# A new order in the one list of steps that seven pipeline stages follow on every engine

**Profiler page.** One profiled execution on the slowest core, in us unless ns is written; L12 is line 12 of the kernel. 1 busy time (PEld: TensorE's weight loads), 2 busy tenths in 40 slices (PEclk: granted clock), 3 DMA queues, 4 the chain that ended last, 5 costly groups with the idle time before them and its releaser, 6 DMA issues.

```text
span 9443.1 us, 143221 instructions
## 1 busy us (share of the span) xinstructions
PE 6764.1 (72%) x42008; PEld 6022.9 (64%) x42008; DVE 6539.3 (69%) x22984; ACT 2631.8 (28%) x7114; POOL 6014.1 (64%) x6344
## 2 busy tenths in 40 slices
PE   4777777767777777677777776777777767777775
PEld 3666666666666666666666666666666666666665
DVE  5767767776677677776776776767767767676674
ACT  3222222222222222222222222222232222222320
POOL 2666666666666666666666666666666666666666
PEclk7656656666666666666666665666666666666666
DMA  1111111111111111111111111111111111111111
GB/s 41 48 49 45 48 48 46 49 46 46 50 46 46 49 46 50 46 46 49 46 46 50 46 49 45 46 50 46 45 50 46 50 46 46 49 46 45 51 44 48
DMA packets 233706, 444.10 MB, mean 47 GB/s; under 512 B 118976, under 2 KB 131264, under 8 KB 232640
## 3 DMA queue, kind: packets, MB, share of 16 engines
q0 software_dynamic: 202752, 415.64, 16.0%
q1 hardware_dynamic: 22784, 16.10, 0.8%
q10 hardware_dynamic: 7296, 1.85, 0.1%
HBM read 431.33 MB, written 1.85 MB: 46 GB/s over the span
## 4 chain that ended last, share of the span: by engine, by line
PE 39%; DVE 34%; issue 16%; ACT 7%; POOL 2%; DVEq 1%; DMA 0%; ACTq 0%; POOLq 0%; SPq 0%
PE head_bank L1068 14%; PE row_bank L1068 7%; PE text_bank L1068 6%; PE wide_bank L1068 6%; DVE state L564 5%; PE mix_bank L1068 3%; DVE state L726 3%; DVE state L722 3%; DVE dense_w L803 2%; POOL G L426 2%; ACT L905 2%; ACT hid L905 2%; PE hidden_bank L1068 2%; DVE state L789 1%; DVE pos L693 1%
## 5 line engine op out<-in xcount | busy, mean ns | idle before, releaser
L426 POOL DMA_INDIRECT G<-table,rows x6336 | 6004.5, 948 | 3385.0 <-issue 1903.2
L1068 PE MATMUL head_bank<-spread,G 128*128 128x128 f32 x12672 | 1838.2, 308 | 45.9 <-DMA G<-table,rows 45.9
L1068 PEld LDWEIGHTS head_bank<-spread,G 128*128 128x128 f32 x12672 | 1754.1, 223 | 58.9 <-issue 58.9
L803 DVE SCALAR_TENSOR_TENSOR dense_w<-row_bank,e1T 128x226 f32<-128x226 f32 x1024 | 398.6, 389 | 666.5 <-PE row_bank L1068 666.3
L1068 PE MATMUL row_bank<-bc_parts,own_row 128*128 128x113 bf16 x4096 | 535.4, 295 | 419.6 <-DVE state L574 394.0
L1068 PEld LDWEIGHTS row_bank<-bc_parts,own_row 128*128 128x128 bf16 x4096 | 375.8, 138 | 564.9 <-DVE state L574 486.1
L590 DVE TENSOR_TENSOR state<-state,row_bank 128x452 f32<-128x452 f32 x512 | 302.1, 621 | 583.9 <-PE row_bank L1068 583.9
L1068 PE MATMUL text_bank<-hid,wide 128*128 128x77 f32 x2048 | 455.1, 392 | 312.6 <-ACT hid L905 312.6
L1068 PEld LDWEIGHTS text_bank<-hid,wide 128*128 128x128 f32 x2048 | 405.5, 294 | 363.3 <-ACT hid L905 363.1
L1068 PE MATMUL hidden_bank<-hn,wide 128*128 128x77 f32 x2048 | 440.6, 385 | 244.1 <-DVE hn L500 244.1
L1068 PEld LDWEIGHTS hidden_bank<-hn,wide 128*128 128x128 f32 x2048 | 408.8, 296 | 281.7 <-DVE hn L500 264.7
(11 more groups left out here) (230 smaller groups left out, 13578.3 us busy)
## 6 DMA issues: line engine op xcount, KB each, us to landing
G<-table,rows POOLq DMA_INDIRECT x6336, 2.5
xin<-patches SPq DMA_DIRECT2D x64, 108.0 KB, 2.3
wide<-wide_w SPq DMA_DIRECT2D x1, 3761.0 KB, 13.0
tok_i<-tokens SPq DMA_DIRECT2D x64, 38.5 KB, 3.2
dense_tab<-table SPq DMA_DIRECT2D x2, 1024.0 KB, 21.4
fused<-res ACTq DMA_DIRECT2D x64, 28.2 KB
slim<-slim_w SPq DMA_DIRECT2D x1, 528.5 KB, 15.1
```

What stands on the lines that cost most here:

```text
L426: g.indirect_dma_start(out=G[:, j, :], out_offset=None, in_=table, in_offset=bass.IndirectOffsetOnAxis(ap=rows[:, p, t:t + 1], axis=0)).th ...
L803: v.scalar_tensor_tensor(out=part, in0=both[:, 0], scalar=float(TOP), in1=e1T[:, :].unsqueeze(1).to_broadcast([128, UNIT, T]), op0=ALU.is_ ...
L1068: return t.matmul(o, lhsT, rhs, start=start, stop=stop)
```

**Old kernel.**

| | before |
|---|---|
| median of 3 runs | 9447.3 us (9442.2 to 9455.17) |
| the profiled execution, its own time | 9445.08 us |
| span in the trace | 9443.1 us |
| TensorE matmul busy | 6764.1 us (72%) |
| VectorE busy | 6539.3 us (69%) |
| GpSimd busy | 6014.1 us (64%) |
| ScalarE busy | 2631.8 us (28%) |
| mean granted TensorE clock | 0.646 |
| chain that ended last | PE 39%, DVE 34%, issue 16%, ACT 7%, POOL 2% |

**Reference program.**

```python
h = concat([patches @ W.T + b,                  # 36 image tokens
            text_model(x_txt)], axis=1)         # embed, linear recurrence, LN, 4 x (LN, 128->512 gelu, 512->128), head
h = h + merge_W(concat([mamba(LN(h)), flip(mamba(flip(LN(h))))]))   # two selective scans, 128 x 16 states
n = LN(h)
q = (n @ Wq) / 8                                # 8 heads of 64
score, ind = product_key_topk(n)                # per head: top 16 of 64 and 64 sub-keys, then 16 of the sums
k = sum(softmax(score) * keys_table[ind]);  v = sum(softmax(score) * values_table[ind])
h = h + causal_attention(q, k, v) @ Wo
```

**Patch.** Only the string TURN changes. It still holds 17 T, 15 M, 15 K, 12 D, 12 L, 4 H and 4 A, and each stage's steps keep their order among themselves; only how the stages alternate differs.

```diff
-TURN = """M T D M D T M D H D M T D H D D M T D H D T D H D D A M T A M M A T M M A T M T M M T M M
-          L L T K K L K K K T K L L K K L T K L L K L K T L K L T K L T K K T"""
+TURN = """H M D T D M H D M T D T D H T M D H D D D D D D A T M A T M A M T M M M A T M
+          T M M T M T L K K K K T L M K K T K L L K L K L T K L K T K L L L L T K T K K L"""
```

**After the run.** The kernel now needs 10.4% less time.

The changed kernel takes 8461.4 us (median of 4 runs, 8449.9 to 8477.3) against 9446.7 us; the ratio is 0.8956, with a 95% interval of 0.894 to 0.8971.

A forecast was written before the change was run, and what follows sets the result against it. Step order was taken to bound the kernel, with neither TensorE nor VectorE full. Savings of 13.5 us a turn less a 6 us charge gave 7.5 net, times 64.3 turns 482 us, so 8965 us, range 8680 to 9320.

The forecast's parts named there:

- the dense units: VectorE's 10.4 us a turn behind mix, text and gather-sum steps on TensorE: 5.4 saved, 5 left.
- the products with C: VectorE's 9.1 us a turn in the scans, mostly for T6: about 2.9 saved by placing T6 after M6.
- the row numbers: VectorE's 7.3 us a turn for T15 and then K13: 3.2 saved with T15 a step earlier.
- the centring: VectorE's 2.0 us a turn at the centring: freed by placing T10 ahead of L0.
- the charge: 6 us a turn taken off the 13.5 saved, for exposed latency, delayed decays and new queues; 7.5 net.
- The first two reasons: M4 and M5 lose dense steps hiding ScalarE latency; T6's gelu delays the second scan's decays; within the 6 us charge.
- The third: Each engine freed early meets the next queue on TensorE; part of the 6 us charge, not priced separately.
- The feared other way: Scans' inputs behind attention's products and gelu inside scans exposed: 16 us eaten, turn 2.5 us longer, 9608 us; slower overall 0.10.
- GpSimd as not binding: GpSimd, busy 95.58 us of a 146.9 us turn, was taken not to limit the kernel.

The follow-up runs named there:

- the dense part's new order alone: The kernel before with the new step order only from the turn's first step to M6: 9139.4 us, ratio 0.9678.
- the keys part alone: The kernel before with the new step order only from M14 to the end of the turn: 9173.5 us, ratio 0.9711.
- the scan part alone: The kernel before with only A2 moved ahead of M6 and T6 between M6 and M7: 9236.2 us, ratio 0.9778.

**Why the prediction had the direction right and half the size.**

**The cause.** The kernel took 8461 instead of 9447 us, a ratio of 0.896, because VectorE waits far less for TensorE steps that were listed ahead of the one it needed. All engines follow one list, so a TensorE product that waits for its own input holds up every later product, also of other stages. Moving such steps, with no instruction changed, took 1016 us from VectorE's 2706 us of waits, at nearly the same busy time (6539 and 6553 us) and granted TensorE clock (0.646 and 0.658). The largest item is the dense stage, whose wait fell from 666 to 143 us; with that part's old order put back alone, the kernel took 8962 us.

**Which waits would go.** The forecast named four: the dense units, the products with C in the scans, the row numbers that release the gathers, and the centring behind the dense head's sum. All four fell, and no other wait on TensorE fell by more than 10 us. This was right.

**What they would give: the failing step.** The forecast reckoned 13.5 us a turn from the four, and they gave 19.7. Two terms of that sum were too small, and these 6.2 us are the larger part of the miss.

For the products with C the forecast reckoned 2.9 us a turn, from moving one text step, T6, into the scans; 6.5 us went. Their wait of 6.27 us in a turn had two TensorE steps ahead of it: T6, and ahead of T6 the transposes of attention (1.83 us), which the new list moves too and the forecast did not count. Inside the scans VectorE has work of its own while T6 holds TensorE, and only 2.17 us are left to wait there. With these two steps moved alone the wait fell by 391 us in all (583.9 to 192.9); how it divides between them was not tried.

For the dense units the forecast reckoned 5.4 us, leaving 5; 8.2 us went and 2.2 are left, most of it in front of the first units. It took the convolution as lost cover ahead of these first units, but the wait there grew only from 1.18 to 1.67 us (one turn of each kernel), with 0.9 us a turn of new waiting at the addition before it. It also counted one gather-sum step as the only one left in the way. The new list leaves two, and a text step with the first of them; the convolution, in its new place, hides that pair. The row numbers (3.2 forecast, 3.4 measured) and the centring (2.0 forecast, 1.6 measured) were well sized.

**What would be lost again: a charge without rows.** The forecast then took off 6 us a turn, for three reasons and with no row behind the figure: ScalarE latency that the dense steps had hidden, the gelu of T6 delaying the second scan's decays, and "each engine freed early meets the next queue on TensorE". The waits that grew come to 3.8 us, all on TensorE: attention's masking 1.5, the scans' inputs 1.4 (for T6), the addition ahead of the dense units 0.9. So the charge was 2.2 us too large. The first two reasons cost VectorE next to nothing: in the kernel after, its waits on ScalarE for the decays are too small to be listed, and those for the scans' B and C inputs come to 4 us in all.

The third does not hold as a general rule. With the dense part's new order alone (305 us saved) the wait of the products with C stayed at 583.5 us (583.9 before) and that of the row numbers at 468.6 (468.1), though four smaller waits grew by 63 us in all. With the keys part alone (271 us saved) the dense units waited 36 us more; with the scan part alone (208 us saved) neither they nor the row numbers waited more. The three alone save 784 us, together 985. Part of that difference is the cut, since the scan part alone puts one attention step right behind another, for 65 us of waiting that the full list hides behind the scans' inputs; most of the rest is spread over waits of 30 us and less each, told by the totals and not traced further.

**The feared other way.** The forecast's rival had the scans' inputs exposed behind attention's products and the gelu exposed inside the scans, costing 16 us a turn, for 9608 us. T6 within the scans did cost VectorE a wait: 2.17 us in the turn shown, and for all of the scans' inputs 1.4 us a turn more than before, far less than moving it saved. Behind attention's products the scans' first inputs do not wait at all in that turn.

**Inside the dense part.** With only the mix step M4 (the products that make the steps dt) put back in the middle of the dense units the kernel took 8619 us (158 more), with only the gather-sum steps put back among them 8590 (129 more). Both are the same effect: a TensorE step that VectorE does not need yet, ahead of one that it does.

The Trainium skill, Perfetto Trace Analysis, Optimization Strategy, says to look for the gaps on the engine that matters and for what blocks each. The traces agree: the four gaps read that way were the ones that went. The same section says that the same gap repeating can mean too few buffers; here a gap of 4.82 us came back turn after turn in front of the dense units and went with a new order, with no buffer added.

**What to carry to other kernels.**

Where several stages share one static order, read the bottleneck engines' waits one turn at a time, and ask of each whether the releasing engine was late with that very step or was held by another listed ahead of it. The second kind goes with a move, and most of its length may be counted if the moved steps come to stand where the waiting engine has work of its own: here 523 of 666 us and 415 of 584. List every step that stands in the way, before and after; a step left out of that list, and cover not seen, left two terms of this forecast too small by 6.4 us a turn. Take off only new waits that can be named and priced from rows; the flat 6 us, partly for "the next queue", stood against 3.8 us of new waits.

**What was not expected of the hardware.**

The gathers on GpSimd are now close to setting the pace. Its indirect DMAs are busy for 6030 us and spend 1905 us between each other in issue, together 7936 of the 8452 us span. The forecast took GpSimd as not binding from its busy 95.58 us of a turn's 146.9, and it did not bind; but with the gaps of issue the gathers of a sequence take some 124 us (7936 / 64, an estimate), against a turn of 131.3 us now. These are GpSimd's waits for the row numbers before, and then its two largest waits after the change.

```profile
POOL G L426 <- DVE rows L751: 1473.3, 63, 160.1
```

```profile
POOL G L426 <- issue: 1905.4, 6254, 0.3
POOL G L426 <- DVE rows L751: 457.0, 64, 152.5
```

Before, GpSimd waited 1473 us for the row numbers; 457 us are left, 152.5 of them ahead of the first gather. So a still better order alone could save some 300 us at most, as an estimate from these rows (457.0 less 152.5) that takes the gaps of issue as given; from there on, the gathers themselves would have to be fewer or cheaper. That is read from the rows and was not tried.
